# Tokens kept on chip after quantizing, weights as the standing operand, and row sums and clearing given to other engines

### What is the reference?

```python
y = layernorm(tokens)                                  # (32, 273, 192)
qkv = fake_quant(y) @ fake_quant(w_qkv) + b_qkv        # one scale for a whole tensor
q, k, v = split_heads(qkv)
attn = softmax(fake_quant(q) @ fake_quant(k).T * hd ** -0.5)
out = fake_quant(attn) @ fake_quant(v)
y2 = fake_quant(merge_heads(out)) @ fake_quant(w_proj) + b_proj
# fake_quant(x): scale = max|x| / 127, so the maximum over all of x comes before any use of it
```

### What does the change do?

Quantize stage: the weights become the standing operand (five blocks of 128 of the 576 columns), the 273 tokens of a sample the moving one; the five products of a sample are reduced in two parts, three banks and two. ScalarE takes the first rounding pass. The turned tokens of all samples stay in one tile YT, and the copy in memory and its stores and loads go. Qkv stage: reads YT, and ScalarE scales two of the three parts of V. Row stage: the bias moves from VectorE to GpSimd; in 4 of 14 units the row sums are taken by VectorE with a reduction two units later, and not by ScalarE's accumulation; GpSimd clears the product stage's tiles, one sixteenth a round, and its copies of the last rows become one instruction a sample. The product stage's own clearing goes. The loops over samples in the quantize and qkv stages are written out. The experts' weights get their place later, after the product stage. The diff, cut:

```diff
+    CHUNKS = (0, 128, 256, 384, 3 * D - 128)
+    PARTS = (slice(0, 3), slice(3, 5))
...
+                act.wait_ge(fill_set, 2)
+                act.activation(C["YT"][D2:128, 1, :, :].rearrange("c b n -> c (b n)"),
+                               C["half"][D2:128, 0:1].to_broadcast([128 - D2, B * NE]), ACT.Identity, scale=0.0,
+                               bias=fill[D2:128, 0:1]).then_inc(filled, 1)
...
+
+                def enlarge(b):
+                    act.wait_ge(y_loaded[b % 2], 16 * (b // 2 + 1))
+                    if b >= 2:
+                        act.wait_ge(yq_ready, b - 1)
+                    act.activation(big[:, b % 2, :, :], yt[:, b % 2, :, :], ACT.Identity, scale=isx, bias=rounding[0:NT, 0:1]
+                                   ).then_inc(big_done, 1)
+
+                def take(b):
+                    act.wait_ge(turned, b + 1)
+                    for k in range(2):
+                        K = (128, D2)[k]
+                        ins = act.activation(YT[0:K, k, b, 0:N].rearrange("c (p i) -> c i p", i=3),
+                                             pt[b % 2][0:K, k, :, 0:NT], ACT.Copy)
+                    ins.then_inc(yT_ready, 1)
+
+                for b in range(2):
+                    enlarge(b)
+                for b in range(B):
+                    take(b)
+                    if b + 2 < B:
+                        enlarge(b + 2)
...
+                v.memset(rounding[:, :], ROUND).then_inc(const_set, 1)
+
+                def quantize(b):
+                    v.wait_ge(big_done, b + 1)
+                    if b >= 2:
+                        v.wait_ge(turned, b - 1)
+                    v.tensor_scalar(yq[:, b % 2, :, :], big[:, b % 2, :, :], ROUND, None, ALU.subtract).then_inc(yq_ready, 1)
+
+                def maxima(b, h):
+                    v.wait_ge(product[h], b + 1)
+                    v.tensor_reduce(tile_max[:, b, PARTS[h]], pj[:, PARTS[h], 0:N], AX.X, ALU.max, apply_absolute_value=True
+                                    ).then_inc(reduced[h], 1)
+
+                for b in range(2):
+                    quantize(b)
+                for b in range(B):
+                    maxima(b, 0)
+                    if b + 2 < B:
+                        quantize(b + 2)
+                    maxima(b, 1)
...
+                def turn(b):
+                    pe.wait_ge(yq_ready, b + 1)
+                    if b >= 2:
+                        pe.wait_ge(yT_ready, b - 1)
...
+                    ins.then_inc(turned, 1)
+
+                def products(b, h):
+                    if h == 0:
+                        pe.wait_ge(yT_ready, b + 1)
+                    pe.wait_ge(reduced[h], b)
+                    for c in range(5)[PARTS[h]]:
+                        for k in range(2):
+                            ins = pe.matmul(pj[:, c, 0:N], wint[:, k, CHUNKS[c]:CHUNKS[c] + 128], YT[:, k, b, 0:N],
+                                            start=(k == 0), stop=(k == 1))
+                    ins.then_inc(product[h], 1)
+
+                for b in range(2):
+                    turn(b)
+                for b in range(B):
+                    products(b, 0)
+                    if b + 2 < B:
+                        turn(b + 2)
+                    products(b, 1)
...
-                def load(it, s):
-                    sp.wait_ge(v_mm[s], it)
-                    sp.dma_start(yT[:, s, 0, :], T["YQ"][bass.ds((it * 2 + s) * D, 128), :]).then_inc(loaded[s], 16)
-                    sp.dma_start(yT[0:D2, s, 1, :], T["YQ"][bass.ds((it * 2 + s) * D + 128, D2), :]).then_inc(loaded[s], 16)
...
+                    act.wait_ge(v_mm, b + 1)
+                    if b >= 2:
+                        act.wait_ge(v_ready, b - 1)
+                    act.activation(vb[:, s, 0:2, :], ps[:, 6, 0:2 * D].rearrange("p (t d) -> p t d", t=2), ACT.Identity,
+                                   scale=av, bias=rounding[:, 0:1]).then_inc(full_out, 1)
...
+    MID = NP // 2
+    BY_VECTOR = (1, 4, 7, 10)
+    LATER = 2
...
+                        for p, pair in enumerate(PAIRS):
+                            n, at = NP * s + p, columns(pair)
+
+                            pool.wait_ge(maxed, it * (2 * NP) + (n + 1))
+                            pool.tensor_tensor(nb[:, s, at], nm[:, s, at], sc[:, ALPHA:ALPHA + 1].to_broadcast([128, len(pair)]),
+                                               ALU.mult).then_inc(biased, 1)
+                            if (s, p) == (0, 1):
+
+                                ones = C["one"][:, 0:1].to_broadcast([128, PRODUCT_TILES // 16])
+                                pool.tensor_tensor(C["tiles"][:, bass.ts(it, PRODUCT_TILES // 16)], ones, ones, ALU.subtract)
+                            if p == 3:
+
+                                pool.wait_ge(loaded[s], it * 16 + 16)
+                                pool.tensor_tensor(qL[:, s, :, :, 0:L], qk[:, s, 0, :, 256:N].unsqueeze(2).to_broadcast([128, 3, 4, L]),
+                                                   block_of[:, :].unsqueeze(1).unsqueeze(3).to_broadcast([128, 3, 4, L]), ALU.mult
+                                                   ).then_inc(left_ready[s], 1)
+
+                        pool_copy(pool, C["nmax"][:, bass.ds((it * 2 + s) * 27, 27)], nm[:, s, :], C["one"][:, :]
+                                  ).then_inc(nm_kept[s], 1)
...
+                        v.wait_ge(nm_kept[s], it)
                         for p, pair in enumerate(PAIRS):
                             n = NP * s + p
-                            bank = 2 * (n % 4)
-                            c0, w = col(*pair[0]), len(pair)
-                            at = slice(c0, c0 + 1) if w == 1 else slice(c0, col(*pair[1]) + 1, col(*pair[1]) - c0)
+                            bank, w = 2 * (n % 4), len(pair)
                             v.wait_ge(scored[n % 4], it * 7 + (n // 4 + 1))
-                            v.tensor_reduce(nm[:, s, at], ps[:, bank:bank + w, 0:N], AX.X, ALU.max, negate=True
+                            v.tensor_reduce(nm[:, s, columns(pair)], ps[:, bank:bank + w, 0:N], AX.X, ALU.max, negate=True
                                             ).then_inc(maxed, 1)
-                            v.wait_ge(maxed, it * 28 + (n + 1))
-                            v.tensor_scalar(nb[:, s, at], nm[:, s, at], sc[:, ALPHA:ALPHA + 1], None, ALU.mult
-                                            ).then_inc(biased, 1)
+                            if p - LATER in BY_VECTOR:
+
+                                u = p - LATER
+                                bank_u = 2 * ((n - LATER) % 4)
+                                v.wait_ge(exp_done, it * (2 * len(BY_VECTOR)) + (s * len(BY_VECTOR) + BY_VECTOR.index(u) + 1))
+                                v.tensor_reduce(zz[s][:, columns(PAIRS[u])], ps[:, bank_u:bank_u + 2, 0:N], AX.X, ALU.add
+                                                ).then_inc(summed[(n - LATER) % 4], 1)
+                            if p == MID:
+
+                                tail = NP * (1 - s) + BY_VECTOR[-1]
+                                v.wait_ge(summed[tail % 4], it * 7 + (0 if s == 0 else tail // 4 + 1))
+                                if s == 0:
+                                    v.wait_ge(summed[(2 * NP - 1) % 4], it * 7)
+                                    v.tensor_copy(C["zsum"][:, bass.ds(it * 54, 27)], zz[1]).then_inc(zz_kept[1], 1)
+                                else:
+                                    v.wait_ge(summed[(NP - 1) % 4], it * 7 + ((NP - 1) // 4 + 1))
+                                    v.tensor_copy(C["zsum"][:, bass.ds(it * 54 + 27, 27)], zz[0]).then_inc(zz_kept[0], 1)
...
+                                if p in BY_VECTOR:
+                                    ins = act.activation(scores, scores, ACT.Exp, bias=nb[:, s, i:i + 1], scale=alpha)
+                                else:
+                                    ins = act.activation(scores, scores, ACT.Exp, bias=nb[:, s, i:i + 1], scale=alpha,
+                                                         accum_out=zz[s][:, i:i + 1])
+                            ins.then_inc(exp_done if p in BY_VECTOR else summed[n % 4], 1)
...
-                pool.memset(k[:, :, :, :, :], 0.0).then_inc(k_zeroed, 1)
-                pool.wait_ge(k_zeroed, 1)
-                chain(pool.memset(kL[:, :, :, :, :], 0.0))
-                chain(pool.memset(va[:, :, :, :], 0.0))
-                chain(pool.memset(vb[:, :, :, :], 0.0))
-                pool.memset(vL[:, :, :], 0.0).then_inc(zeroed, 1)
-                pool.wait_ge(zeroed, 1)
...
+            C["tiles"] = raw.sb("tiles", [128, PRODUCT_TILES], BF16)
             C["wmax"], C["gwmax"] = raw.sb("wmax", [128, 3]), raw.sb("gwmax", [128, 3])
-            qkv_phase(nc, T, C)
+            with ExitStack() as until_row:
+                C["YT"] = until_row.enter_context(nc.sbuf_tensor("c_YT", [128, 2, B, NE], BF16))
+                scales(nc, T, C)
+                quantize_phase(nc, T, C)
```

(108 more changed lines are left out.)

221 lines of the change are left out of this document (78 added, 143 removed).

### What does the profiler show before the change?

One profiled execution on the slowest core, in us unless ns is written; L12 is line 12 of the kernel. 1 busy time (PEld: TensorE's weight loads), 2 busy tenths in 40 slices (PEclk: granted clock), 3 DMA queues, 4 the chain that ended last, 5 costly groups with the idle time before them and its releaser, 6 DMA issues. The chain is left out here.

```text
span 2122.5 us, 38199 instructions
## 1 busy us (share of the span) xinstructions
PE 1527.6 (72%) x10869; PEld 1144.6 (54%) x10869; DVE 1531.2 (72%) x3460; ACT 1203.2 (57%) x3150; POOL 379.0 (18%) x701
## 2 busy tenths in 40 slices
PE   4888378888888844657544444442899986999968
PEld 3888367777777733545311111110555555888858
DVE  3788634655555656868899999998888885888841
ACT  2354223333322302226599999996899984777741
POOL 6011100000000010001111111114466650111100
PEclk9898668888888966889855555555899997999986
DMA  8565400000000002227611111111233326222210
GB/s 175 135 188 163 140 4 1 9 9 9 0 9 9 9 19 78 79 77 222 197 32 32 32 32 39 32 32 33 81 102 97 99 83 193 74 73 73 73 31 3
DMA packets 101623, 147.43 MB, mean 69 GB/s; under 512 B 14399, under 2 KB 83986, under 8 KB 101336
## 3 DMA queue, kind: packets, MB, share of 16 engines
q1 hardware_dynamic: 99440, 144.74, 24.1%
q0 software_dynamic: 1536, 1.90, 0.5%
q10 hardware_dynamic: 608, 0.31, 0.1%
HBM read 97.72 MB, written 49.17 MB: 69 GB/s over the span
## 5 line engine op out<-in xcount | busy, mean ns | idle before, releaser
L1354 ACT ACTIVATE rw_ps<-rw_ps,rw_nb 128x273 f32<-128x273 f32 x864 | 405.6, 924 | 5.3 <-DVE rw_nb L1337 5.3
L1354 ACT ACTIVATION_READ_ACCUMULATOR rw_ps<-rw_ps,rw_nb 128x1 f32 x864 | 391.0, 671 | 0.0
L1334 DVE TENSOR_REDUCE rw_nm<-rw_ps 128x2 f32<-128x546 f32 x448 | 313.5, 700 | 12.6 <-PE rw_ps L1311 7.1
L1311 PE MATMUL rw_ps<-rw_qk 32*128 32x273 bf16 x768 | 155.3, 404 | 198.1 <-ACT rw_ps L1354 186.8
L1643 ACT ACTIVATE pr_e<-pr_ps 128x819 f32<-128x819 f32 x288 | 234.0, 854 | 35.3 <-PE pr_ps L1587 26.5
L1311 PEld LDWEIGHTS rw_ps<-rw_qk 32*128 32x128 bf16 x768 | 39.6, 100 | 313.8 <-ACT rw_ps L1354 290.3
L1719 DVE TENSOR_SCALAR pr_p<-pr_e 128x822 bf16<-128x822 f32 x288 | 174.5, 648 | 26.8 <-ACT pr_e L1643 15.8
L307 PE MATMUL im_psx<-im_weff,im_xt 120*128 120x193 f32 x784 | 145.0, 351 | 8.2 <-DMA im_xt<-in_xcol 7.1
L1587 PE MATMUL pr_ps<-pr_q,pr_k 128*128 128x273 bf16 x768 | 140.1, 285 | 11.7 <-DMA pr_q<-kept_QK 11.2
L307 PEld LDWEIGHTS im_psx<-im_weff,im_xt 120*128 120x128 f32 x784 | 143.1, 207 | 8.9 <-DMA im_xt<-in_xcol 7.3
L2026 PE MATMUL out_ps<-fin_w2h,out_hh 128*112 128x192 f16 x468 | 116.0, 248 | 6.2 <-DVE out_hl L2152 6.2
(11 more groups left out here) (372 smaller groups left out, 3647.9 us busy)
## 6 DMA issues: line engine op xcount, KB each, us to landing
im_xt<-in_xcol SPq DMA_DIRECT2D x49, 480.0 KB, 9.5
kept_QK<-qk_qko SPq DMA_DIRECT2D x32, 411.0 KB, 2.7
rw_qk<-kept_QK SPq DMA_DIRECT2D x32, 411.0 KB, 3.3
pr_k<-kept_QK SPq DMA_DIRECT2D x128, 51.4 KB, 1.8
pr_q<-kept_QK SPq DMA_DIRECT2D x32, 205.5 KB, 2.5
qz_yt<-kept_Y SPq DMA_DIRECT2D x32, 204.8 KB
out_hin<-kept_H SPq DMA_DIRECT2D x26, 252.0 KB, 3.1
out<-out_out SPq DMA_DIRECT2D x26, 252.0 KB
```

What stands on the lines that cost most here:

```text
L1311: ins = pe.matmul(ps[:, bank + c, 0:N], qk[r, s, 0, g, t * 128:(t + 1) * 128], qk[r, s, 1, g, 0:N], start=True, stop=True)
L1334: v.tensor_reduce(nm[:, s, at], ps[:, bank:bank + w, 0:N], AX.X, ALU.max, negate=True).then_inc(maxed, 1)
L1354: ins = act.activation(ps[:, bank + c, 0:N], ps[:, bank + c, 0:N], ACT.Exp, bias=nb[:, s, i:i + 1], scale=alpha, accum_out=zz[:, s, i:i + 1])
```

### How long did it take before?

| what | value |
|---|---|
| time, median of 3 (lowest, highest) | 2127.92 us (2126.46, 2127.99) |
| profiled execution: time, span | 2124.34 us, 2122.5 us |
| busy PE, DVE, ACT, POOL over the span | 1527.6, 1531.2, 1203.2, 379.0 us |
| ScalarE waited in the row stage for VectorE's bias | 5.3 us in total |
| PE waited in the qkv stage for the token loads | 24.1 us in total |
| VectorE, one pass of a sample's rounding in the quantize stage (91x576, either pass) | 0.52 and 0.46 us |
| GpSimd clearing ahead of the product stage, five tiles | 5.6, 0.7, 3.9, 1.5, 1.1 us |
| TensorE's first wait for q in the product stage | 11.2 us |

### What was predicted before the run?

It took a quantize ring between TensorE and VectorE, both unfilled, and ScalarE in the row stage as bounds. Gains of 8 + 17 + 5 + 5 = 35 us gave 2093 us, likely range 2055 to 2125 us.

### Faster or slower?

Faster: a run takes 1.7% less time than it did.

| | before | changed |
|---|---|---|
| time, median (lowest to highest) | 2127.95 us (2126.46 to 2128.92) | 2090.7 us (2088.86 to 2092.67) |
| ratio, with its 95% interval | | 0.983 [0.9815, 0.9846] |
| span of the profiled execution | 2122.5 us | 2087.9 us |

A forecast was written before the change was run, and what follows sets the result against it.

The forecast's parts named there:

- Quantize stage, forecast 8 us: Quantize stage: fewer, wider matmuls and one VectorE pass less, but a ring of 123 us in all against 131 us; gives 8 us.
- The ring: Quantize stage: TensorE's turning of sample b+2 waits for VectorE's quantize, which stands behind sample b's first maxima; 3.85 us a sample.
- The ring's six terms: Quantize stage, per sample: first maxima 1.0, quantize 0.46, turning 0.78, second products 0.5, second maxima 0.72, handovers 0.4 us.
- the way to slower: Quantize stage: TensorE at lower clock, ring 5 us a sample; row stage loses 25 us; about 2145 us; slower 0.13.
- Qkv stage, forecast 17 us: Qkv stage: token loads and a VectorE pass over V go; about 2.6 us a sample, 107 to some 90 us.
- Row stage, forecast 5 us: Row stage: 256 of 864 sum reads leave ScalarE, 23 us; 18 us given back for late biases and copies; keeps 5.
- Product stage, forecast 5 us: Start of the product stage: its clearing goes, for which the keys waited the first 5.6 us; 5 us less.

### Why was the prediction right?

The prediction was 2093 us and the time 2090.7 us: 37 us below before, where the sum had 35. The direction and the size of the whole were right. That the sum came within 3 us is partly luck: the four stages were forecast at 8, 17, 5 and 5 us and gave 12.7, 13.9, 1.0 and 6.6 us by the traces, so errors of up to 5 us cancel, and the terms of the quantize and product stages came near for another reason than the one given.

**The main cause.** 27 of the 37 us come from the quantize stage (12.7 us by the traces) and the qkv stage (13.9 us); with the row stage and the clearing put back as they were, the kernel took 2099.6 us and kept them. In both stages VectorE gave one pass a sample to ScalarE, and putting that pass back alone undoes most or all of the stage's gain. With the first rounding of the quantize stage back on VectorE alone the kernel took 2136.2 us, above the kernel before. With V's scaling back alone it took 2100.6 us, 9 of the qkv stage's 14 us. What the wider matmuls and the tokens kept on chip are worth by themselves is not shown: neither was put back alone.

**Quantize stage, forecast 8 us, measured 12.7 us: the mechanism right, the size lucky.** The step was that the new order makes a ring (quantize, turning, second products, second and first maxima) that neither engine's busy time shows, of 3.85 us a sample. The ring was there: with VectorE's quantize merely put ahead of the maxima the kernel fell to 2053.5 us and the period from 3.28 to 2.30 us. The size was one that the stage never has: 3.28 us at the full clock, 4.65 us at the lower. The turning was taken at 0.78 us; at the full clock it takes 0.54 us, and 0.78 us at the lower one. (The ring's six terms add up to 3.86 us, not 3.85.) The 8 us themselves came from an uneven comparison: 32 times the ring, 123 us, was set against a window of 131 us, which also holds the filling and the emptying of the stage. In the steady part the kernel before took 3.84 us a sample, so a ring of 3.85 us would have gained nothing there. The changed kernel took 3.52 us on average, which is 9.3 us over 29 periods. The way from the last quantize to the next stage is 4.7 us shorter (8.5 against 13.2 us), and the start 1.3 us longer.

**The clock, named as the way to slower.** The forecast's way to slower was that TensorE, less busy in this stage, gets the lower clock there, and the ring takes 5 us a sample. Its own terms (160 us for 131 in this stage, 25 us lost in the row stage, 17 and 5 us still gained elsewhere) add up to some 2160 us, not to the 2145 us that it gives. It happened in part: the first 30 us of the stage ran at 0.50 and at 4.65 us a sample, then TensorE was granted 1.00. Over the whole stage the clock did not fall but rise, from 0.83 to 0.87, although TensorE was busy for 55% of it and before for 66%. With the first rounding back on VectorE it stayed at about 0.53 through 135 us, the period was 5.20 us, and the kernel lost 45 us where the ring alone explains some 18. What tips the clock isn't shown by these runs.

**Qkv stage, forecast 17 us, measured 13.9 us.** The forecast had VectorE rid of a pass, the token loads gone and 2.6 us a sample. The period came to 2.31 us, with ScalarE now busy for 96% of the steady part, but the kernel before ran at 2.81 us, and the start stays: the first store of V comes 15 us into the stage in both kernels, and in the changed one the first products of V wait 7.7 us of it for GpSimd. With V's scaling back on VectorE the stage is 9 us longer. The loads and all else that changed there are worth the other 5 us while VectorE sets the pace, although TensorE's waits had been put down to the loads for 24 us.

**Row stage, forecast 5 us, measured 1.0 us: the step that missed.** It said that ScalarE saves 23 us and that the clearing and the copies give back 18 us; the start of the stage had no term in it. From the first exponential to the last the kernel before took 406.4 us and the changed one 396.6 us, so the work itself gained 9.8 us, more than the 5 forecast. In the periods, giving 8 of a sample's 27 row sums to VectorE saves 0.54 us a sample where nothing is cleared (12.68 to 12.14 us; 17 us in 32 samples), and a clearing, 1.68 us of GpSimd's time, costs 0.57 us, 9 us in 16 rounds. With all sums on ScalarE, and the rest as changed, the stage took 424.4 us, so sharing the sums is worth 10.9 us net. The start took the gain away again: GpSimd now makes the biases, and at the head of the stage it runs a maximum over partitions, with a gap of 6.8 us ahead of it and one of 7.0 us behind it. The first exponential starts 15.1 us into the stage, before at 5.3 us, which is 9.8 us. With that instruction replaced by a copy, and the maximum so left out, the stage took 9.4 us less and the kernel 2080.9 us.

**Product stage, forecast 5 us, measured 6.6 us: right size, another cause.** The forecast had the keys waiting for the clearing. They did, but by the timeline of the kernel before it was VectorE, held up by the clearing, that mattered:

```profile
1464.07 5.58 POOL L1498 MEMSET pr_k<- 128x6576 bf16 x1 [0.84 <-POOLq L97]
...
1465.95 3.77 DVE L1652 COPY pr_zwide<-pr_zrow 1x128 f32<-1x128 f32 x1
...
1469.68 1.75 SPq L1447 DMA_DIRECT2D pr_k<-kept_QK  x4
...
1470.50 3.94 POOL L1501 MEMSET pr_va<- 128x4608 bf16 x1
...
1471.23 3.67 DVE L1661 TENSOR_SCALAR pr_lnz<-pr_lnz,c_sc 128x864 f32<-128x864 f32 x1 [0.35 <-ACT c_sc L1632]
...
1480.41 3.10 SPq L1476 DMA_DIRECT2D kept_QK<-pr_parts  x2
...
1489.43 1.55 PE L1587 MATMUL pr_ps<-pr_q,pr_k 128*128 128x273 bf16 x6 [11.22 <-DMA pr_q<-kept_QK]
```

Both VectorE instructions end just after a clearing ends (1469.7 and 1474.9 against 1469.65 and 1474.44). Without the clearing, in the changed kernel:

```profile
1437.94 0.22 DVE L1679 COPY pr_zwide<-pr_zrow 1x128 f32<-1x128 f32 x1
...
1439.66 0.76 DVE L1688 TENSOR_SCALAR pr_lnz<-pr_lnz,c_sc 128x864 f32<-128x864 f32 x1 [0.35 <-ACT c_sc L1659]
```

They took 0.22 and 0.76 us: 3.55 + 2.91 = 6.5 us on the chain of the softmax scales. What that chain makes is stored (1480.41), the load of q waits for that store and for the keys, and the first products wait for q. They start 25.3 us into the stage before and 19.2 us in the changed kernel (1455.29 - 1436.11), 6.1 us earlier. The keys' loads are issued from 1469.68 to 1473.8 and take 1.9 us each (median) to land, so they are in place before the store begins: the store came last, not the keys. With the row stage and the clearing put back as they were, the two instructions took 3.77 and 3.68 us again and the stretch from the product stage on 7.0 us more. No run frees the keys and leaves VectorE held up, so the part of each is read from the traces.

### What carries over to other kernels?

Where two engines hand work back and forth and neither is full, write down the ring of waits in program order and move one producer ahead before moving work: one reordering gave 37 us here, as much as the whole change. Compare period with period: a window over a whole stage, divided by its samples, also holds the filling and the emptying. Ask of every instruction moved to GpSimd what that engine does at the start of the stage and which of its instructions have gaps around them. Price a step at both granted clocks of TensorE, since a kernel can stay at the lower one: with one more pass of 0.5 us a sample on VectorE the clock was 0.53 through a stage that otherwise leaves 0.50 after 30 us.

### What did the runs show that was not expected?

- GpSimd's maximum over partitions sits between two idle gaps of 6.8 and 7.0 us in which it waited for nothing that the profile shows; with a plain multiply in its place both vanish. They stood in the kernel before too (7.2 and 6.9 us), off ScalarE's way. The Trainium skill, "GPSIMD Engine Reference", section "2.1 Instruction dispatch", says that the first call of a freshly loaded routine costs about 6 us and shows no instruction. The gaps fit that; that the cause is a load of code is inferred. The first GpSimd copy of the qkv stage, after another such maximum, had a gap of 9.6 us too, which no run here took away.
- VectorE's copy and multiply on SBUF took 3.77 and 3.67 us while GpSimd cleared, and 0.22 and 0.76 us without it; VectorE's reduction of 128x864 in the same clearing took its usual 1.05 us. The Trainium skill, "SBUF — State Buffer", section "Who interferes with whom", has copies and tensor_scalar in the fast modes blocked for the whole length of a GpSimd instruction and reductions never; the trace agrees for these three. A multiply of 128x1 inside the same clearing (at 1470.66) took 0.15 us, as without it.
- A read of ScalarE's accumulated sum costs 0.09 us from start to start, and leaving out 8 of 27 saved 0.54 us a sample, not 8 x 0.09 = 0.72 us.
- In the changed kernel the number of the quantize stage's 4.65 us periods differs from one profiled execution to the next: 5 in the changed kernel's, 2 in that without the maximum over partitions, 8 in those with the row stage as before and with V's scaling on VectorE, 11 in that with all sums on ScalarE, though the stage's code is the same. Each costs 1.37 us above the 3.28 us, which is some 12 us between the extremes, as much as the 10 us that putting V's scaling back or leaving out the maximum made in the medians; for those two the stages' own times are the better measure. The kernel with VectorE's quantize ahead of the maxima, whose stage leaves the lower clock within a few samples, stayed within 2.3 us in its four runs.
